# Four moves in the first layer of a four-layer kernel: an earlier release of a PSUM slot, a product on Pool, a norm's averages behind the gate's first layer, an output projection by input halves

### Which function is being tuned?

```python
x = group_norm(hidden_states, pre_g, pre_b) + pos_emb
s1 = silu(conv2d(x, sa_w1, sa_b1, 0))
s2 = silu(conv2d(s1, sa_w2, sa_b2, 1))                      # 3x3
spatial_weights = sigmoid(conv2d(s2, sa_w3, sa_b3, 0))
spatial_enhanced = x * spatial_weights
sh = group_norm(x, norm_g, norm_b)                          # as (b, pixels, c)
standard_out = attention(sh @ wq.T, sh @ wk.T, sh @ wv.T)   # 8 heads of 32
msh = spatial_enhanced                                      # as (b, pixels, c)
for wqm, wkm, wvm in ((wq0, wk0, wv0), (wq1, wk1, wv1)):    # 2 heads of 128
    parts.append(attention(msh @ wqm.T, sh @ wkm.T, sh @ wvm.T))
combined = concatenate([standard_out, *parts])
fused = silu(combined @ ff_w1.T + ff_b1) @ ff_w2.T + ff_b2
out = group_norm(fused @ out_w.T + out_b, post_g, post_b) + residual
```

### What was edited?

1. When a big head's query or key projection is taken out of slot 2, ScalarE's first copy frees the slot; the second copy now reads the first one's result in SBUF, and a new signal tells Pool that both are there.
2. The product of the input with the gate goes from VectorE to Pool, ahead of Pool's subtractions; its readers wait on a new signal.
3. The gate's first convolution comes at big step 4 in place of the second norm's averages, which come at step 6; VectorE does the gate's first layer ahead of the second norm's variance and scaling, and Pool's part of that norm comes after its last addition for the first big head. The same order holds ahead of the first image.
4. VectorE finishes the first half of the hidden layer before it begins the second, and TensorE begins the output projection with the first half for both outputs.
5. VectorE's addition to a small head's sum comes after the maximum of j = 0 in place of j = 1.

```diff
-    front = ["stat_pre", "stat_norm", "c1", "c2", "c3", "q0", "k0", "q1", "v0", "v1"]
+    front = ["stat_pre", "c1", "stat_norm", "c2", "c3", "q0", "k0", "q1", "v0", "v1"]
...
-    front_after = {1: "stat_pre", 4: "stat_norm", 5: "c1", 11: "c2", 14: "c3"}
-    gate_after = (6, 12, 15)
+    front_after = {1: "stat_pre", 4: "c1", 6: "stat_norm", 11: "c2", 14: "c3"}
+    gate_after = (5, 12, 15)
...
                 else:
-                    sp.wait_ge(vecs.sem, vecs.done(n, "msh1"))
+                    sp.wait_ge(gated.sem, gated.at(n, CK))
...
             def split(n, job):                              # Pool
                 a, b = "qk".index(job[0]), int(job[-1])
-                slots.wait_drained(pool, n, job)
+                pool.wait_ge(big_high.sem, big_high.at(n, extras[-2 * BIG:].index(job) + 1))
                 pool.tensor_tensor(qkm[:, a, b].bitcast(F32R), qkm[:, a, b], comb[:, 2 * b + a], ALU.subtract).then_inc(big_low.sem, 1)
             def entry(n, follows):
+                pool.wait_ge(vecs.sem, vecs.done(n, "gate"))
+                for c in range(CK):
+                    pool.tensor_tensor(msh[:, c], x0[:, c], th, ALU.mult).then_inc(gated.sem, 1)
                 for job in extras[-2 * BIG:]:
                     split(n, job)
-                pool.wait_ge(vecs.sem, vecs.done(n, "msh1"))
+                pool.wait_ge(gated.sem, gated.at(n, CK))
...
                     if follows and (b, t) == (0, 3):
                         pool.wait_ge(added[0].sem, added[0].at(n, added_at[bigs[b], t]))
                         borders(n + 1)
+                    if follows and (b, t) == (0, NT - 1):
                         scaling(1, n + 1)
...
                 slots.wait_full(act, n, job)                # ScalarE, split
-                act.activation(qkm[:, a, b], slots.tile(job)[:], ACT.Copy)
-                act.activation(comb[:, 2 * b + a].bitcast(F32R), slots.tile(job)[:], ACT.Copy).then_inc(slots.free_sem(job), 1)
+                act.activation(qkm[:, a, b], slots.tile(job)[:], ACT.Copy).then_inc(slots.free_sem(job), 1)
+                slots.wait_drained(act, n, job)
+                act.activation(comb[:, 2 * b + a].bitcast(F32R), qkm[:, a, b], ACT.Copy).then_inc(big_high.sem, 1)
...
-                pe.wait_ge(vecs.sem, vecs.done(n, "h1"))
-                for o in range(CK):
-                    project(n, f"o{o}", wf2, hid, o)
+                for c in range(CK):
+                    pe.wait_ge(vecs.sem, vecs.done(n, f"h{c}"))
+                    for o in range(CK):
+                        job = f"o{o}"
+                        if c == 0:
+                            slots.wait_free(pe, n, job)
+                        for h, out in enumerate(halves(slots.tile(job))):
+                            mm = pe.matmul(out, wf2[:, c, o * P:(o + 1) * P], hid[:, c, h * HALF:(h + 1) * HALF], start=c == 0, stop=c == CK - 1)
+                        if c == CK - 1:
+                            mm.then_inc(slots.full_sem(job), 1)
...
                 group_moments(dve, n, x0, stats, small[1], gn[1][0])
+            def norms_end(n):
                 group_variance(dve, n, small[1], gn[1][0], slots, "stat_norm", EPS)
...
-                        dve.wait_ge(vecs.sem, vecs.done(n, "gate"))
-                        for c in range(CK):
-                            step(dve.tensor_tensor(msh[:, c], x0[:, c], th, ALU.mult))
...
-                        if t > 1 and j == 1:
+                        if t > 1 and j == 0:
                             group_add(n, g, HG // 2, t - 1)
                 if follows:
                     norms(n + 1)
                     gate_net(n + 1, 1)
+                    norms_end(n + 1)
                 normalize(n, 0, "den_g0")
...
                     dve.sem_inc(slots.free_sem(f"f{c}"), 1)
-                for c in range(CK):
                     step(dve.scalar_tensor_tensor(out=hid[:, c], in0=fin[:, c], scalar=1.0, in1=hid[:, c], op0=ALU.add, op1=ALU.mult))
```

More of the change, by code:

```diff
@@ L295, in layer0 @@
     slot_jobs.append(front + beside + main[SLOTS - 1::SLOTS] + ["den_g1"])
-    front_after = {1: "stat_pre", 4: "stat_norm", 5: "c1", 11: "c2", 14: "c3"}
-    gate_after = (6, 12, 15)
-    front_vec_steps = ["x0_0", "x0_1", "sh0", "sh1", "u1", "g1_0", "g1_1", "g1_2", "u2", "s2"]
-    vec_steps = (["gate", "msh0", "msh1"] + ["norm_0", "norm_1", "norm_2", "norm_3"]
-                 + ["hu0", "hu1", "h0", "h1"])
+    front_after = {1: "stat_pre", 4: "c1", 6: "stat_norm", 11: "c2", 14: "c3"}
+    gate_after = (5, 12, 15)
+    front_vec_steps = ["x0_0", "x0_1", "u1", "g1_0", "g1_1", "g1_2", "sh0", "sh1", "u2", "s2"]
+    vec_steps = (["gate"] + ["norm_0", "norm_1", "norm_2", "norm_3"]
+                 + ["hu0", "h0", "hu1", "h1"])
     front_act_steps = ["aff0", "aff1", "th1", "th2", "qhi0", "khi0", "qhi1", "khi1"]
@@ L379, in layer0 @@
         residual_loaded = sig("residual_loaded", 16)
+        gated = sig("gated", CK)
+        big_high = sig("big_high", 2 * BIG)
         big_low = sig("big_low", 2 * BIG)
@@ L889, in extra @@
                         if job == "qm0":
-                            pe.wait_ge(vecs.sem, vecs.done(n, "msh1"))
+                            pe.wait_ge(gated.sem, gated.at(n, CK))
                     for c in range(CK):
@@ L1222, in _ @@
             norms(0)
-            for layer in (1, 2):
-                gate_net(0, layer)
+            gate_net(0, 1)
+            norms_end(0)
+            gate_net(0, 2)
             for job in ("q0", "k0", "q1"):
```

### What does the profiler show before the change?

How to read it: one execution, slowest core, us unless ns; L and a number is a source line. 1 busy time by engine, 2 the same in 40 slices (tenths; PEclk the granted TensorE clock), 3 DMA queues, 4 the chain that set the end, 5 groups by cost and what they waited for, 6 DMA issues and landing times. The chain is left out here.

```text
span 3855.7 us, 40626 instructions
## 1 busy us (share of the span) xinstructions
PE 3342.4 (87%) x13808; PEld 1998.7 (52%) x13808; DVE 2404.2 (62%) x2102; ACT 1399.1 (36%) x1487; POOL 1501.2 (39%) x789
## 2 busy tenths in 40 slices
PE   4899899899998998998998996999999697487876
PEld 2444444444454454454454345777777586365654
DVE  2756666666666666666666634777777525366766
ACT  1452452442542542532533522222222122234343
POOL 1453462462562561651742632334333101133434
PEclk9999999999999999999999998999999898698988
DMA  2432433423423413513604501000000201101000
GB/s 89 105 98 72 108 84 92 102 72 99 106 57 99 115 48 99 132 32 101 151 10 105 141 11 46 22 22 24 30 33 11 103 1 63 64 11 44 22 33 33
DMA packets 70810, 259.49 MB, mean 67 GB/s; under 512 B 12384, under 2 KB 16480, under 8 KB 63200
## 3 DMA queue, kind: packets, MB, share of 16 engines
q1 hardware_dynamic: 54624, 173.23, 14.4%
q0 software_dynamic: 16000, 83.89, 10.5%
HBM read 48.15 MB, written 33.55 MB: 21 GB/s over the span
## 5 line engine op out<-in xcount | busy, mean ns | idle before, releaser
L1139 DVE TENSOR_REDUCE l_mcol<-l_slot 128x1 f32<-128x1024 f32 x640 | 769.6, 1222 | 445.1 <-PE l_slot L819 441.8
L679 ACT ACTIVATE l_probs<-l_slot 128x1024 f32<-128x1024 f32 x640 | 630.7, 1022 | 573.3 <-PE l_slot L819 301.1
L819 PE MATMUL l_slot<-l_stack 96*128 96x512 f32 (+2 forms) x2304 | 749.6, 449 | 84.6 <-ACT l_probs L679 52.3
L572 POOL TENSOR_TENSOR l_sums<-l_sums,l_probs 128x1024 f32<-128x1024 f32 x256 | 664.7, 2596 | 116.1 <-ACT l_probs L679 104.6
L819 PEld LDWEIGHTS l_slot<-l_stack 96*128 96x128 f32 (+2 forms) x2304 | 407.4, 196 | 503.3 <-ACT l_probs L679 194.8
L931 PE MATMUL l_out<-l_probs,l_v 128*32 128x512 f32 x2048 | 275.2, 613 | 0.0
L965 PE MATMUL l_slot<-l_stack 128*128 128x512 f32 x768 | 254.6, 439 | 0.0
L974 PE MATMUL l_out<-l_probs,l_v 128*128 128x512 f32 x512 | 241.6, 594 | 1.3 <-ACT l_probs L679 1.3
L572 POOL TENSOR_TENSOR l_sums<-l_probs 128x1024 f32<-128x1024 f32 x48 | 114.4, 2384 | 235.6 <-ACT l_probs L679 202.4
L2261 POOL TENSOR_TENSOR l_sum<-l_sum,l_probs 128x1024 f32<-128x1024 f32 x48 | 120.3, 2506 | 212.3 <-ACT l_probs_hi L2320 212.3
L591 POOL TENSOR_TENSOR l_qm_km<-l_qm_km,l_combined 128x1024 fp32r<-128x1024 f32 x32 | 75.3, 2353 | 321.8 <-ACT l_combined L726 321.8
(11 more groups left out here) (283 smaller groups left out, 6030.1 us busy)
## 6 DMA issues: line engine op xcount, KB each, us to landing
l_stack<-l_probs SPq DMA_DIRECT2D x384, 128.0 KB, 2.9
l_sums<-l_probs POOLq DMA_DIRECT2D x48, 1024.0 KB, 7.0
l_x<-x SPq DMA_DIRECT2D x32, 1024.0 KB, 5.0
l_sums<-l_probs POOLq DMA_DIRECT2D x48, 512.0 KB, 4.9
l_stack<-l_combined SPq DMA_DIRECT2D x16, 1024.0 KB, 5.8
l_stack<-l_qm_km SPq DMA_DIRECT2D x16, 1024.0 KB, 4.6
l_sums<-l_probs SPq DMA_DIRECT2D x8, 1024.0 KB, 5.0
l_combined<-x SPq DMA_DIRECT2D x8, 1024.0 KB, 6.0
```

Source lines behind the costliest of these rows:

```text
L572: pool.tensor_tensor(dst, dst if t > 1 else pr[:, tile_at[hd, 0] % RING], pr[:, tile_at[hd, t] % RING], ALU.add)\
L679: act.activation(pr[:, e % RING], slots.tile(f"s_{hd}_{t}")[:], ACT.Exp, scale=scale).then_inc(exped.sem, 1)
L819: mm = pe.matmul(out, l, r[:, h * HALF:(h + 1) * HALF], start=i == 0, stop=i == len(left) - 1)
L1139: dve.tensor_reduce(mcol[:, i, t:t + 1], slots.tile(job)[:], AX.X, ALU.max).then_inc(slots.free_sem(job), 1)
```

### How fast was the old version?

| | |
|---|---|
| time of the profiled execution | 3857.41 us |
| its span | 3855.7 us |
| TensorE matmul busy | 3342.4 us (87%) |
| TensorE weight load busy | 1998.7 us (52%) |
| VectorE busy | 2404.2 us (62%) |
| ScalarE busy | 1399.1 us (36%) |
| Pool busy | 1501.2 us (39%) |

### Faster or slower?

The changed kernel takes 3774.18 us (median of 4 runs, 3772.01 to 3779.08); the kernel before takes 3861.12 us (median of 4, 3854.22 to 3862.51). The profiled execution after has a span of 3770.3 us against 3855.7 us.

A forecast was written before the change was run, and what follows sets the result against it. TensorE, busy nearly throughout, was taken as the bound, a wait counting only if not waited for again behind it. Terms of 25, 8, 11, 6 and 2 us summed to 52 us; some might come back: 3812 us, range 3790 to 3843.

The forecast's parts named there:

- The place of the addition: VectorE's addition to a small head's sum, moved one maximum earlier: the prediction gave it no term in its sum.
- The third slot: First layer's big projections: freed after ScalarE's first copy, three of four 1.03 us TensorE waits go in eight images, 25 us.
- The gate's product: With the products on Pool, TensorE's 0.95 us wait for maxima held up by them on VectorE goes: 8 us.
- The second norm and the first image: TensorE's 1.52 us wait for averages goes in seven images, 11 us; half the 12.2 us transfer wait before image one, 6 us.
- The output projection: Of 16.8 us of waits over eight images, seven images' gain is waited for again at the next first maximum; 2 us stay.
- The forecast loss: Some of the 52 us sum may come back as waits for exponentials, giving 3812 us.

### Why was the prediction wrong?

**The main cause of the measured outcome.** TensorE bounds this layer (matmuls for 2060 of its 2232 us in the changed kernel), and the change takes five separate stalls from it, each worth 13 to 21 us of the whole. Put back one at a time in the changed kernel (3774.2 us), they cost: the late release of the third slot 20.9 us (3795.0 us), the late place of VectorE's addition 20.4 us (3794.6 us), the old order of gate and second norm 19.7 us (3793.9 us), the gate's product on VectorE 16.2 us (3790.4 us), the output projection that waits for the whole hidden layer 13.5 us (3787.7 us). Together 90.7 us, where the whole change brought 86.9 us. In the profiles, which show the layer by itself, it became longer by 21.9, 25.4, 14.3, 14.7 and 7.5 us in the same order: together 83.8, where the whole change took 81.9 us from it. The intervals of the five overlap, so their order is not settled; that none of them is the whole is. The prediction had 3812 us, in 3790 to 3843 us, from a sum of 52 us: the direction was right, the size was not. The step that failed is that it put the move of VectorE's addition at nothing (20.4 us); beside it, it sized the output projection at 2 us (13.5 us) and the gate's product at 8 us (16.2 us).

**The place of the addition: missed.** The heading of this study counts four moves; the addition is the fifth item of the change. The prediction took no term for moving it by one maximum, and spoke of waits for exponentials only as of something that might come back. In the kernel before, the second group's first addition begins behind a maximum and takes 3.4 us; an exponential waits 3.3 us for the ring slot that the addition still reads, and TensorE waits 2.3 us in each image for the PSUM slot that this exponential drains. With the place put back alone this chain returned in all eight images, and the kernel took 20 us more. The trace of the kernel before listed 52.3 us of waits for exponentials, longest 2.1 us, the largest single line of that list. A total over 141 small waits looks like one even cost; its longest entry, eight times over, was the clue.

**The third slot: right in its main part, a little large.** Forecast was that with the slot freed after the first copy three of four waits of 1.03 us an image go, 25 us; measured 20.9 us. Part of the wait ahead of a transpose did move to the next projection, as forecast: it waits 1.05 us for the row in place of 0.43. What was not seen is that the wait behind the last projection came back too, as waits of 0.40 us for maxima, since TensorE there runs into VectorE. Without the clock the waits come to 17 us (with the late release the phase of the first maxima takes 45.9 us in place of 43.8 in the images in which the clock stays up); the clock, which with the late release fell inside this phase in three of eight images, added some 5 us in the profiled execution.

**The gate's product: half the size.** Forecast was that with the product on Pool one wait of TensorE for maxima goes, 0.95 us an image, 8 us; measured 16.2 us. A second wait of 0.40 us stood right behind the first one and was not counted. And here the idle rows hold less than the waits cost: from start to start of the same matmuls the place takes 7.62 us with the product on VectorE and 5.73 us without, 1.89 us for 1.35 us of idle rows; the matmuls' rows, which overlap where nothing waits, do not overlap across a wait. Eight times that is 15 us. With the product on VectorE the granted clock also fell behind these waits in four of eight images, but it stood at 1.2 GHz for no longer in all (38 us from the first maxima to the second group of heads, against 48 us in the changed kernel), so it does not explain the size.

**The second norm and the first image: about right.** Forecast was that TensorE's wait of 1.52 us for the norm's averages goes in seven images, 11 us, and half of a wait for a transfer ahead of the first image, 6 us; 17 together. With the old order put back the kernel took 19.7 us more, 14.3 us of it in this layer by the profile. In the two traces the big heads' steps are 1.77 us an image shorter, and the first image's loop begins 4.0 us earlier; the wait for the transfer fell from 12.2 to 9.4 us.

**The output projection: the wait that was to eat the gain ate half of it.** Forecast was that what TensorE wins, 1.7 us an image, is waited for again at the next image's first maximum, because the stack's transfer does not start earlier, and that about 2 us stay in the last image. Put back alone, the projection cost 13.5 us. The prediction read the 0.37 us wait of one image as the state of all. In the trace of the kernel before, four of the seven images in the loop had no such wait, so there was room: over these images the wait grew from 0.26 to 1.05 us on average, 0.8 us of the 1.7 us won, and 0.9 us stayed. And behind the last image, where no work of a next one fills the gaps, the way from the last product of the big heads to the last norm became 4.2 us shorter (37.6 to 33.3 us), twice the 2 us forecast: TensorE's wait for the hidden layer fell from 5.1 to 2.2 us, and the second output is now complete one projection half, not a whole, behind the first. These two come to about 10 us; with the projection put back alone the runs lie 5 to 20 us higher, so the 13.5 us are not finer than that.

**The forecast loss did not come.** Three of the 52 us were held back for waits for exponentials that might return; in the changed kernel these waits fell from 52.3 to 31.5 us, the longest 0.3 us.

**What stays open.** The place of the addition, changed alone in the kernel before, brought only 5 us. Its trace shows the stall gone (15.8 us less in the second group of heads over eight images) and the first maxima longer by 9.1 us; among the images one to six of the loop the granted clock fell inside that phase in five, which took 49.2 to 51.1 us, and stayed up in one, which took 47.8 us as in the kernel before. The falls had moved there from the second group of heads, where seven of eight images of the kernel before had one. So what one part is worth depends on the others, and here it did so by the clock; why the clock falls at that place stays open.

### What carries over to other kernels?

Price every hunk of a diff, also the one-line ones: look up what waits for the instruction that moves, on every engine, before it is called indifferent. In a list of waits read the longest beside the total, since a large total of small waits can hide one stall for each pass of the loop. A wait of 0.4 us seen once behind a gain is not a bound on that gain: look at all passes of the loop, and treat the last pass, which has no next one to fill its gaps, as a case of its own. Price a wait from start to start of the same matmuls with it and without it, since the idle row alone came to 1.35 us where 1.89 us were lost. And compare two traces from the same instruction: a row that merges several matmuls can begin at another one of them.

### What did the runs show of the hardware?

**Waits of TensorE and a falling clock.** In the changed kernel the granted clock falls from 2.4 to 1.2 GHz for a few microseconds in each image, behind waits of 0.40 us that end the first maxima (stretch and length in us; busy time and count of TensorE, weight load, VectorE, ScalarE, Pool; granted clock, DMA share, GB/s):

```profile
896.09:939.90 43.81, 40.12 (x115) 20.60 (x116) 34.59 (x30) 11.68 (x13) 16.42 (x7) 1.00 0.46 121
939.90:942.00 2.10, 1.57 (x7) 0.71 (x6) 1.80 (x3) 2.03 (x3) 0.00 (x0) 1.00 0.00 0
942.00:950.00 8.00, 7.20 (x22) 4.19 (x21) 5.48 (x5) 2.50 (x5) 2.35 (x1) 0.59 0.00 1
950.00:955.00 5.00, 4.31 (x16) 2.40 (x14) 3.58 (x3) 4.03 (x5) 0.79 (x1) 0.97 0.21 79
```

The wait of 2.1 us that VectorE's late addition causes in the second group of heads had a fall behind it as well. With only that addition late in the changed kernel, the wait of 2.13 us ends at 1038.95 us, and then:

```profile
1040.00:1043.50 3.50, 3.50 (x13) 1.03 (x13) 1.76 (x2) 1.90 (x2) 3.09 (x3) 0.52 0.49 94
```

Both kernels with this wait have such a fall in seven of their eight images; the six kernels without it have none in 48 passes of this stretch. With the gate's product on VectorE the clock falls, in four of eight images, right behind the waits of 0.95 and 0.40 us. So a wait that comes or goes can move a fall to another place. The length of one wait does not settle it: from 896.09 to 939.90 us the changed kernel has waits of 1.49 and 1.05 us, and 1.00 was granted there (the first line above). The Trainium skill, "TensorE: Matmul & The Clock Gate", section "A second HAM failure mode: psum-queue depth-cycling", tells of a kernel in which TensorE's frequent small gaps between groups of matmuls make the clock swing between its two levels; these traces agree, with 0.58 to 0.60 granted behind waits of 0.4 to 1.0 us.

**Additions on VectorE and Pool in turn.** An addition of VectorE that takes 1.22 us when Pool reads nothing takes 3.41 us beside Pool's additions, and Pool's two take 5.97 us: about 2.39 + 1.22 + 2.39 us, one behind the other. The Trainium skill, "SBUF — State Buffer", section "Who interferes with whom", says of the port pair that VectorE and GpSimd share that one op has it at a time; the trace agrees, with these 5.97 us. The maxima, which read PSUM, keep their 1.2 us beside Pool (1.21 us beside these additions, two in 2.35 us beside the gate's product). So the product on Pool made no maximum longer, and the addition that ScalarE waited for was so long because it ran beside Pool's.
